# Delta rule of a 12-stage decoder: key norms earlier, output turn and projection one sequence later on three banks, next group's first sequence moved up

## The diff under test

The first group's norms are copied and its key norms begun right after the rates; the coefficients are formed before the last tile's taps; the first sequence's decays, keys and values are made before the second pair of norms. In the turn stage the turn and the projection of an output come a step later, on one of three banks in place of two, and VectorE does the sum of squares one step later, all taps, and then the gate. At the last steps of a group the first sequence of the next group is done before the last output is turned. The arithmetic is the same.

```diff
-    bank_y, bank_out, ... = bank[0], bank[2:4], ...
+    bank_y, bank_out, ... = bank[0], bank[2:5], ...
+    def out_of(k):
+        return bank_out[k % B % 3]
 # GpSimd
             for part in range(4):
                 key_norms(0, part)
+            stage_decays(0)
+            mask_coefficients(0)
             square_tile(3, first_squares(2))
             square_tile(4, first_squares(3))
...
-                for s in range(B + 1):
+                for s in range(B + 2):
+                    if s >= 2:
+                        norm_outputs(first + s - 2)
                     if more and s in (0, 1, 3, 4):
                         square_tile(first + B + (0, 1, None, 2, 3)[s], sq)
-                    if s >= 1:
-                        norm_outputs(first + s - 1)
 # TensorE
+                if k == 1:
+                    tile_read(pe, 7)
+                elif n == 1:
+                    pe.wait_ge(added, k - 1)
...
             project(7)
+            decays(0)
+            keys(0)
+            turn_values(0)
             tile_norms(0, 2)
             tile_norms(0, 3)
             turn_norms(0, 1)
...
-                for s in range(B + 2):
+                for s in range(B + 3):
                     k = first + s
                     if s <= B:
                         carry_beside_far_corner(k if s < B else k - 1, s < B, s > 0)
+                    if s >= 3:
+                        turn_outputs(k - 3)
                     if more and s < B:
                         project_values(hg + 1, s)
...
-                    if s >= 2:
-                        turn_outputs(k - 2)
+                    if s >= 3:
+                        project_out(k - 3)
                     if 1 <= s <= B:
                         outputs(k - 1)
-                    if s >= 2:
-                        project_out(k - 2)
+                    if more and s == B + 1:
+                        keys(first + B)
+                        decays(first + B)
+                        turn_values(first + B)
 # ScalarE
+            silu(7)
+            exp_decays(0)
+            scale_values(0)
             keep_norms_T(0, 1)
-            silu(7)
...
                     if 1 <= s <= B:
                         keep_far(k - 1)
+                    if s >= 3:
+                        keep_yT(k - 3)
...
-                    if s >= 2:
-                        keep_yT(k - 2)
...
+                    if more and s == B + 1:
+                        exp_decays(first + B)
+                        scale_values(first + B)
 # VectorE
             finish_rates()
+            keep_norms(0, 0)
+            key_norms(0)
             for i in range(3):
                 tap(5, i)
             for i in range(3):
                 tap(6, i)
-            keep_norms(0, 0)
-            key_norms(0)
+            coefficients(0)
             for i in range(3):
                 tap(7, i)
-            keep_norms(0, 1)
...
+                if hg == 0:
+                    scale_decays(0)
+                    decayed_keys(0)
+                    keep_norms(0, 1)
+                    query_norms()
...
                     if 2 <= s <= B + 1:
+                        square_sums(k - 2)
+                    if more and s == B + 1:
+                        coefficients(hg + 1)
+                        query_norms()
+                    if more and 1 <= s <= B:
+                        for i in range(3):
+                            tap_values(hg + 1, s - 1, i)
+                    if 2 <= s <= B + 1:
                         gate_outputs(k - 2)
-                    if s >= 3:
+                    if 3 <= s:
                         add_outputs(k - 3)
...
-                    if more and 1 <= s <= B:
-                        tap_values(hg + 1, s - 1, 0)
-                        tap_values(hg + 1, s - 1, 1)
-                    if 1 <= s <= B:
-                        square_sums(k - 1)
-                    if more and 1 <= s <= B:
-                        tap_values(hg + 1, s - 1, 2)
+                    if more and s == B + 1:
+                        scale_decays(first + B)
+                        decayed_keys(first + B)
```

More of the change, by code:

```diff
@@ L2556, in tile_done @@
             engine.wait_ge(pooled, pool_tiles.index(M) + 1)
-    bank_y, bank_out, bank_carry, bank_norm, bank_rates = bank[0], bank[2:4], bank[1], bank[7], bank[6]
+    bank_y, bank_out, bank_carry, bank_norm, bank_rates = bank[0], bank[2:5], bank[1], bank[7], bank[6]
     bank_gate, bank_half = bank[4:6], bank[5:7]
@@ L2596, in stage_decays @@
                     after(pool, o_made, k)
-                    after(pool, out_made, k)
+                if n == 1:
+                    after(pool, out_made, k - 1)
                 nc.gpsimd.tensor_tensor(later[:, u, :, :], bc(g.tables["le"], 1, G), bc(rate[:, n, heads], 2, T),
@@ L2631, in _ @@
                 first, more = B * hg, hg + 1 < GROUPS
-                for k in range(first, first + B):
+                for k in range(max(first, 1), first + B):
                     stage_decays(k)
@@ L2712, in keys @@
                     if hg == 0:
-                        for M in (5, 6, 7):
-                            tile_read(pe, M)
+                        tile_read(pe, 6)
                     else:
@@ L2717, in keys @@
                         pe.wait_ge(far_kept, k)
-                if n == 1:
-                    after(pe, added, k - 1)
+                if k == 1:
+                    tile_read(pe, 7)
+                elif n == 1:
+                    pe.wait_ge(added, k - 1)
                 after(pe, p_ready, k - 1)
@@ L2729, in decays @@
                 u, hg = k % 2, k // B
-                if k % B == 0 and hg > 0:
+                if k == 0:
+                    tile_read(pe, 5)
+                elif k % B == 0:
                     pe.wait_ge(v_convolved, 8 * hg)
+                    pe.wait_ge(added, k - 2)
                 pe.wait_ge(later_ready, k + 1)
@@ L2742, in turn_values @@
                         pe.wait_ge(v_ready, 8 * hg)
+                    pe.wait_ge(beta_in, 1)
+                if n == 1:
                     pe.wait_ge(norms_kept, 2 * hg + 2)
-                    pe.wait_ge(beta_in, 1)
                 after(pe, r_ready, k - 1)
@@ L2819, in outputs @@
             def outputs(k):
-                n, u = k % B, k % 2
+                n = k % B
                 pe.wait_ge(z_kept, k + 1)
-                after(pe, added, k - 1)
+                after(pe, added, k - 2)
                 for h in range(G):
-                    last = nc.tensor.matmul(bank_out[u][:, h * DV:(h + 1) * DV], PT[:, n, h, :], z[:, h, :],
+                    last = nc.tensor.matmul(out_of(k)[:, h * DV:(h + 1) * DV], PT[:, n, h, :], z[:, h, :],
                                             start=True, stop=True)
@@ L2828, in turn_outputs @@
             def turn_outputs(k):
-                u = k % 2
                 pe.wait_ge(gated, k + 1)
                 for h in range(G):
-                    last = nc.tensor.transpose(bank_out[u][:, h * T:(h + 1) * T], y[:, h, :], g.ident)
+                    last = nc.tensor.transpose(out_of(k)[:, h * T:(h + 1) * T], y[:, h, :], g.ident)
                 last.then_inc(o_turned, 1)
             def project_out(k):
-                u = k % 2
                 pe.wait_ge(yT_kept, k + 1)
@@ L2839, in project_out @@
                     at = (G * (k // B) + h) * D
-                    last = nc.tensor.matmul(bank_out[u][:, 0:D], yT[:, h, :], w["wo"][:, at:at + D],
+                    last = nc.tensor.matmul(out_of(k)[:, 0:D], yT[:, h, :], w["wo"][:, at:at + D],
                                             start=(h == 0), stop=(h == G - 1))
@@ L2861, in _ @@
                 first, more = B * hg, hg + 1 < GROUPS
-                for k in range(first, first + B):
+                for k in range(first + 1, first + B):
                     keys(k)
@@ L2947, in keep_blocks @@
                 act.wait_ge(a_ready, k + 1)
-                if n == 0:
+                if n == 0 and k > 0:
                     act.wait_ge(normed, 4 * (k // B) + 4)
@@ L3002, in square @@
                 after(act, var_ready, k)
-                nc.scalar.activation(osq, flat(bank_out[k % 2]), ACT.Square).then_inc(squares_ready, 1)
+                nc.scalar.activation(osq, flat(out_of(k)), ACT.Square).then_inc(squares_ready, 1)
             def keep_yT(k):
@@ L3007, in keep_yT @@
                 after(act, out_made, k)
-                nc.scalar.activation(yT, flat(bank_out[k % 2]), ACT.Copy).then_inc(yT_kept, 1)
+                nc.scalar.activation(yT, flat(out_of(k)), ACT.Copy).then_inc(yT_kept, 1)
             act.wait_ge(w.loaded, 16)
@@ L3032, in _ @@
             silu(6)
+            silu(7)
+            exp_decays(0)
+            scale_values(0)
             keep_norms_T(0, 1)
-            silu(7)
             for hg in range(GROUPS):
                 first, more = B * hg, hg + 1 < GROUPS
-                for k in range(first, first + B):
```

(37 more changed lines are left out.)

## What the kernel has to compute

```python
q = silu(causal_conv(h @ Wq, conv_q)); k = silu(causal_conv(h @ Wk, conv_k)); v = silu(causal_conv(h @ Wv, conv_v))
gk = -exp(A_log) * softplus(h @ Wgk + dt_bias); beta = sigmoid(h @ Wb + b_b)
q = l2norm(q) * DK ** -0.5; k = l2norm(k)
def step(S, (qt, kt, vt, bt, gt)):           # over 128 tokens, for each sequence and head
    S = S * exp(gt)
    delta = (vt - kt @ S) * bt
    S = S + outer(kt, delta)
    return S, qt @ S
o = rmsnorm(o, eps=1e-5) * g_norm_weight * silu(h @ Wg)
x = x + o @ Wo
```

## The kernel as it stood

| what | before |
|---|---|
| median of three runs | 1511.31 us (1509.51 to 1512.99) |
| profiled execution | 1513.18 us, span 1511.4 us |
| TensorE busy in 690 to 760 us, granted clock | 56.16 of 70 us, 0.86 |
| TensorE busy in 825 to 890 us, granted clock | 50.47 of 65 us, 0.95 |
| TensorE busy in 955 to 1000 us, granted clock | 35.92 of 45 us, 0.89 |
| VectorE busy in 825 to 890 us | 38.03 of 65 us |
| sums of squares in the second group's turn stage start at | 830.20, 839.18, 845.53, 852.20, 858.86, 866.21, 872.56, 878.12 us |

### One profiled run, no edit

One profiled execution on the slowest core, in us unless ns is written; L12 is line 12 of the kernel. 1 busy time (PEld: TensorE's weight loads), 2 busy tenths in 40 slices (PEclk: granted clock), 3 DMA queues, 4 the chain that ended last, 5 costly groups with the idle time before them and its releaser, 6 DMA issues. The chain is left out here.

```text
span 1511.4 us, 24342 instructions
## 1 busy us (share of the span) xinstructions
PE 1215.8 (80%) x8927; PEld 772.3 (51%) x8928; DVE 859.2 (57%) x2086; ACT 721.8 (48%) x1459; POOL 328.4 (22%) x337
## 2 busy tenths in 40 slices
PE   6997994568797987658777783879789988797998
PEld 3564553336464653326644651756534444364776
DVE  3564655667585458685586678347643455474111
ACT  2563552341373216585477463437476532364432
POOL 1333100013301003662346350121000034300000
PEclk9998896577799997787897996789899999698999
DMA  7000000200000000000000000034065900000000
GB/s 273 1 2 2 1 2 0 86 1 0 1 2 1 1 1 0 1 1 1 2 1 2 1 1 1 2 122 191 1 138 118 197 1 1 1 2 2 1 1 14
DMA packets 15204, 44.33 MB, mean 29 GB/s; under 512 B 1872, under 2 KB 4976, under 8 KB 14448
## 3 DMA queue, kind: packets, MB, share of 16 engines
q1 hardware_dynamic: 15088, 42.80, 9.6%
HBM read 42.01 MB, written 0.79 MB: 28 GB/s over the span
## 5 line engine op out<-in xcount | busy, mean ns | idle before, releaser
L809 DVE TENSOR_REDUCE L_xattn_top<-banks 128x4 f32<-128x512 f32 x128 | 80.6, 671 | 46.4 <-PE banks L669 46.4
L814 DVE TENSOR_TENSOR L_xattn_p<-banks,L_xattn_top 128x512 f32<-128x512 f32 x128 | 82.4, 686 | 5.1 <-issue 0.4
L766 ACT ACTIVATE L_xattn_p<-L_xattn_p 128x512 f32<-128x512 f32 x128 | 75.7, 630 | 18.2 <-DVE L_xattn_p L814 18.2
L774 ACT ACTIVATE L_xattn_pT<-banks 128x512 f32<-128x512 f32 x128 | 69.7, 595 | 19.8 <-PE banks L682 19.8
L669 PE MATMUL banks<-L_xattn_ks,L_xattn_qT 32*128 32x512 f32 x256 | 75.5, 681 | 1.6 <-ACT L_xattn_qT L755 1.6
L682 PE MATMUL banks<-w_const,L_xattn_p 128*128 128x128 f32 x512 | 69.6, 278 | 6.4 <-ACT L_xattn_p L766 6.4
L1336 DVE TENSOR_TENSOR L_ffn_a<-L_ffn_a,L_ffn_share 128x512 f32<-128x512 f32 x64 | 39.8, 685 | 58.7 <-DMA L_ffn_share<-L_ffn_shares 39.9
L1569 ACT ACTIVATE L_ffn_aT<-banks,L_ffn_shift 128x512 f32<-128x512 f32 x64 | 43.3, 687 | 58.9 <-PE banks L1521 57.3
L1250 PE MATMUL banks<-L_ffn_a,region_a 128*128 128x512 f32 x136 | 67.5, 601 | 4.7 <-DVE L_ffn_a L1336 4.7
L1582 DVE SCALAR_TENSOR_TENSOR x<-banks,L_ffn_combine,x 128x128 f32<-128x128 f32 x64 | 18.0, 344 | 88.7 <-PE banks L1532 88.7
L1241 PE MATMUL banks<-hT,region_a 128*128 128x512 f32 x136 | 68.3, 608 | 0.0
(11 more groups left out here) (509 smaller groups left out, 3012.4 us busy)
## 6 DMA issues: line engine op xcount, KB each, us to landing
L_ffn_share<-L_ffn_shares SPq DMA_DIRECT2D x32, 512.0 KB, 9.8
region_b<-in_L_ffn SPq DMA_DIRECT2D x1, 6216.0 KB, 29.2
region_a<-in_L_ffn SPq DMA_DIRECT2D x1, 4416.0 KB, 13.3
region_b<-in_L_attn SPq DMA_DIRECT2D x1, 3150.5 KB, 10.2
region_a<-in_L_ffn SPq DMA_DIRECT2D x1, 3080.5 KB, 21.9
region_b<-in_L_attn SPq DMA_DIRECT2D x1, 1633.5 KB, 10.8
region_b<-in_L_xattn SPq DMA_DIRECT2D x1, 835.0 KB, 11.4
w_tables<-in_tables SPq DMA_DIRECT2D x1, 832.0 KB, 14.3
```

Source lines behind the costliest of these rows:

```text
L766: nc.scalar.activation(p[:, m % 4, :], p[:, m % 4, :], ACT.Exp, scale=scale).then_inc(exped, 1)
L774: nc.scalar.activation(pT[:, n % 2, 2 * (P % 2) + e, :], tps[e][:], ACT.Copy).then_inc(pT_kept, 1)
L809: nc.vector.tensor_reduce(top[:, i, :], rows_of(score[i][:], 4), X, ALU.max)
L814: nc.vector.tensor_tensor(rows_of(p[:, i, :], 4), rows_of(score[i][:], 4), bc(top[:, i, :], 2, T), ALU.subtract).then_inc(centered, 1)
```

## On the chip

New time over old: 0.9763, so faster.

The changed kernel took 1477.8 us (median of four runs, 1472.48 to 1482.46), the kernel before 1512.15 us beside it (four runs, 1509.51 to 1513.82): a ratio of 0.9763, 95% interval 0.9737 to 0.9788, so 34.3 us less. The profiled execution took 1478.01 us, with a span of 1476.2 us.

A forecast was written before the change was run, and what follows sets the result against it. No engine was held to be full in the three stretches touched; chains and waits between engines bound them. Terms 7 + 15 + 4 = 26 us off 1511.3 gave 1485 us, range 1475 to 1499.

The forecast's parts named there:

- the two waits: Turn stage: TensorE waits 12.0 us for taps and 14.4 us for gated outputs, which the new order was to fill.
- The start: Start of the delta rule: norms copied about 7.6 us sooner, so the powers run under the taps; 7 us gained.
- The turn stage: Taps ahead of the gate, turn and projection set where TensorE waited for ScalarE: 5 us per group, 15 in all.
- the size of a step's matmuls: Turn stage, second group: a step averages 6.49 us, of which its matmuls were said to take about 5.7.
- the first two steps of a group: Turn stage: these steps, at the lower clock, were said to give little.
- Between groups: First sequence moves some 5 us forward, second one's keys still wait for the last addition: 2 us net at each boundary.
- all that the stage won would arrive: Whole delta rule: all 26 us counted as on the path, since nothing in this stage overlaps the next.
- The way to the other side: Turn-stage gates delayed, some 24 steps each wait 1 us more, start's gain eaten: about 1518 us; chance of slower 0.05.

## Looking back

### Why the prediction came close, and which terms were off

**What the gain is, and its main cause.** The delta rule lost 44.4 us, 437.72 to 393.32, and 36.3 of them in the three turn stages with the decays that follow. The forecast named the two waits behind this, TensorE's for the taps (the terms of the values' convolution) and for the gated outputs. Before, each step of the first two groups closed a circle: TensorE projected the next values only after the third tap of the values two back, the third tap stood behind the sum of squares on VectorE, and the sum waited for ScalarE's square of an output that TensorE had just made. One turn of it in the kernel before:

```profile
852.20 0.69 DVE L3205 TENSOR_REDUCE L_attn_ssum<-L_attn_dec 128x4 f32<-128x512 f32 x1 [1.83 <-ACT L_attn_dec L3003]
853.22 0.74 DVE L3098 SCALAR_TENSOR_TENSOR region_a<-banks,region_b,region_a 128x508 f32<-128x508 f32 x1
854.02 1.13 PE L2670 MATMUL banks<-hT,region_b 128*128 128x512 f32 x2 [1.04 <-DVE region_a L3098]
```

TensorE waited about 1.0 us in most steps for the taps, 13.9 us in all, and again for the gated output, 14.4 us. The new order does all taps ahead of the gate, and turns and projects an output a sequence later; TensorE then waits nowhere for taps and 3.2 us for gated outputs. The two parts need each other. With VectorE's old order put back in the changed kernel, which sets the gate and the addition ahead of the taps and the sum ahead of the third one, it took 1499.85 us and the two groups grew by 13.7 and 13.8 us; with the third tap alone moved ahead of the sum in the kernel before it took 1498.19 us, and the two groups shrank by 9.5 and 4.9 us; both parts together shrink them by 16.2 and 13.2. In the third group, which has no taps, the later turn and projection alone bring 6.9 us, also with VectorE's old order put back. The third bank was not tried apart from the later turn.

**The start: 7 us forecast, 8.2 measured.** The reason, that the norms were copied only behind other taps, held for the larger part. With the norms copied late again in the changed kernel the start was 5.0 us longer (75.16 against 70.13 us). The other 3.1 us go with the rest of the new start, whose parts were not tried one by one.

**The turn stage: 5 us for each group, 15 in all, forecast; this term was mis-sized.** From the first to the last sum of squares the groups took 49.79, 47.92 and 38.82 us before and 35.94, 35.94 and 31.97 after: 32.7 us less in place of 15. The six later steps gave 8.8, 7.9 and 7.1 us, and the second step 5.1 and 4.1 us more in the first two groups. Two steps of the reasoning failed.

The first is the size of a step's matmuls, taken as about 5.7 us against a mean step of 6.49 in the second group. Busy time over the six later steps of the second group before, of the two fullest of them, and over the six after (stretch, length, then busy time and count of TensorE, its weight loads, VectorE, ScalarE and GpSimd, granted clock, DMA share, GB/s):

```profile
839.18:878.12 38.94, 31.10 (x286) 25.26 (x284) 26.58 (x68) 21.06 (x41) 16.22 (x12) 1.00 0.00 1
845.53:852.20 6.67, 5.68 (x57) 4.40 (x55) 4.31 (x11) 3.64 (x7) 2.90 (x2) 1.00 0.00 0
852.20:858.86 6.66, 5.62 (x56) 4.36 (x54) 4.30 (x10) 3.64 (x7) 2.61 (x2) 1.00 0.00 0
```

```profile
813.21:844.30 31.09, 29.23 (x269) 24.34 (x269) 25.94 (x68) 21.73 (x41) 16.21 (x12) 1.00 0.00 1
```

Only the two fullest steps have 5.7 us; the mean of the six is 31.10 / 6 = 5.18, so that TensorE stood idle for 7.8 us and not for 5. And the busy time was no fixed floor: it went from 31.10 to 29.23 us. That fits rows that overlap where matmuls follow without a pause: in the changed kernel a turn lasts 0.66 us from 817.88, and the next projection begins at 818.38. For the third group the same 5 us were counted, though its step of 5.45 us has no projection of values; its TensorE was busy for 25.57 of the 32.69 us of these six steps before, and for 25.39 of 25.59 after.

The second is that the forecast gave the first two steps of a group to the lower clock and counted little for them. Only the first was slow of itself. In the second step of the second group the clock had been at 1.00, and TensorE, at work until then, waited 1.88 us for taps; the stretches of 2 us from 831 and 833 us have a clock of 0.74 and 0.50, and the two matmuls that had waited took 2.08 us where they take 1.13 at the full clock. Without the wait the clock stayed at 1.00 and the step fell from 8.98 to 4.85 us; with VectorE's old order put back the wait was again 1.88 us, the clock 0.50 and the step 8.45 us. Over all traces the clock fell in the four second steps that had this wait and in none of the six that had not. The Trainium skill says in "TensorE: Matmul & The Clock Gate", Part 1, that "the default state is throttled, and activity releases the throttle". These rows agree with it: in the kernel before TensorE was busy for all of 833 to 835 us at 0.50, and from 836 to 840 us its clock was 1.00 again.

**Between groups: 2 us at each of two boundaries forecast, 2.9 and 1.3 measured** (last sum of squares to the next inversion, 34.67 to 31.78 and 33.44 to 32.12 us). As forecast, the first sequence moved forward and the second one still waited for the last addition: 852.85, then 856.03 us. But more changed there. TensorE's wait for the last gate, 2.41 and 3.06 us before, became 0.90 at both boundaries, and the clock, which stood at 0.50 for some 10 us at the first boundary (743.3 to 746.6 and 750.1 to 756.8 us) and 3.4 us at the second (883.2 to 886.5), stayed at 1.00 after the change. How much of the 2.9 and 1.3 us is the clock and how much the moved sequence was not tried.

**The sum: 26 us forecast, 44.4 in the stage, 34.3 in the medians.** The forecast said that all that the stage won would arrive, as no stage overlaps the next. In the two traces the rest of the span, whose instructions are the same, grew from 1073.68 to 1082.88 us, 2.2 of it ahead of the delta rule and 7.0 behind; three further traces, of the changed kernel or the one before with a part put back or moved, have 1077.5, 1078.8 and 1079.9. Cut at the first normalisation of each stage, four stages make up 10.6 us, more than the whole difference, and each of them lay near one of two lengths (us):

| stage | before | before, third tap moved | changed | changed, VectorE's old order | changed, norms late |
|---|---|---|---|---|---|
| experts, just ahead of the delta rule | 96.0 | 99.5 | 99.4 | 96.5 | 99.4 |
| second stage behind it | 140.2 | 139.7 | 142.8 | 142.8 | 142.7 |
| third behind | 66.1 | 68.0 | 68.0 | 68.0 | 66.2 |
| fifth and last behind | 131.8 | 134.6 | 134.5 | 134.6 | 132.0 |

The trace before has the shorter length in all four and the changed one the longer. In the experts the clock shows where it comes from. Their first stretches of 5 us (columns as above), in the kernel before and then in the changed one:

```profile
471.00:476.00 5.00, 5.00 (x11) 2.21 (x12) 3.36 (x6) 2.19 (x3) 1.64 (x1) 0.74 0.01 3
476.00:481.00 5.00, 4.31 (x25) 2.88 (x24) 1.96 (x12) 1.43 (x3) 0.00 (x0) 1.00 0.00 0
481.00:486.00 5.00, 5.00 (x25) 3.30 (x24) 2.59 (x9) 3.80 (x6) 0.00 (x0) 1.00 0.00 0
```

```profile
469.80:474.80 5.00, 5.00 (x6) 1.97 (x7) 2.66 (x4) 2.23 (x3) 1.64 (x1) 0.50 0.02 3
474.80:479.80 5.00, 4.31 (x24) 3.21 (x23) 1.56 (x3) 0.60 (x1) 0.00 (x0) 0.84 0.00 0
479.80:484.80 5.00, 5.00 (x11) 2.15 (x11) 1.14 (x11) 2.43 (x3) 0.00 (x0) 0.72 0.00 0
```

TensorE is as busy in both, but its clock came to stay at 1.00 later in the second. This stage runs before anything that was changed, and both orders show both lengths, so there the difference is one between executions. That is not the whole account, if the stage gains as much in the runs without a trace: the medians are over four runs of each kernel, and their interval, 32.1 to 39.8 us less, leaves out 44.4. The second stage behind took its longer length in all three traces of the changed kernel and its variants and in neither of the two others. Whether the change makes later stages slower, and how, stays open. So it is in part luck that 1477.8 us lies near the forecast 1485 (1475 to 1499): a turn stage that gave twice what was counted was partly offset by time that the rest took more. Had all 44.4 us arrived, the time would have been about 1467 us, outside the range.

**The way to the other side**, late gates that cost each of some 24 steps 1 us and lead to 1518 us, did not come about: TensorE waited for gated outputs 3.2 us in all, against 14.4 before. The figure does not follow from its terms either: 24 us less the 7 of the start, on 1511.3, is about 1528 us.

### What to carry to other kernels

Where several engines pass one item round in a loop, look for the small operation whose place in an in-order queue closes the circle; here one tap of 0.75 us behind a sum that waits for the item just made cost 14.4 us of the stage, found as TensorE's wait for that tap. Try such a move together with a later consumer of the item (here a turn one sequence later, on a third bank), since each alone turned the wait into another or made a step longer. Take what an engine must do in a step from all the steps that are counted, here 5.18 us, and not from the fullest, 5.7. And look at the granted clock on both sides of each wait: the second step, with its wait of 1.88 us, lost 3.4 us, 8.98 to 5.57, when the third tap alone was moved.

### What the runs showed of the hardware that was not expected

In the second step of a group a wait of 1.88 us was followed by the fall of TensorE's clock from 1.00 to 0.50, in both groups of the kernel before and again in the changed kernel with VectorE's old order put back. The length of the wait alone does not decide it: in that last run TensorE waited 2.10 us two steps later, in both groups, and its clock stayed at 1.00, as it did with the waits of 1.04 us in the later steps of the kernel before. The row of such a wait, and the stretch around it (the clock is third from the end):

```profile
834.37 1.13 PE L2677 MATMUL banks<-hT,region_b 128*128 128x512 f32 x2 [2.10 <-DVE region_a L3119]
833.00:840.00 7.00, 5.63 (x54) 4.33 (x54) 4.11 (x11) 3.08 (x6) 3.88 (x3) 1.00 0.01 2
```

And the same stage, with the same instructions, took 96.0, 99.5, 99.4, 96.5 and 99.4 us in the five traces, near one of two values, with the clock's rise coming sooner or later.
